# Tokens laid out per core from 128 ahead of its own, with six steps of the second attention placed among the feed-forward units

## What was changed

The host lays the 1024 tokens out for each core in an order of its own, turned so that they begin 128 ahead of the core's first token; the core's own tokens are then always blocks 1 and 2. Mask, rotation tables and the flag for the sequence's start are made per core, and the ends of the halo wrap. The queries come from one projection of the first half's tokens, and the weights and sums that picked them (`own_w`, `select_rows`) are gone. `x_tok` has nine slots: the units are slots 0 to 3, 7 and 8, and 4 to 6. Slot 4 is block 0 a second time, now with the token ahead of its first one; unit 0 has it for the token in front of the core's own. So the last unit has three blocks in place of two, and unit 0 gives keys of slots 1 to 3 alone, key blocks 0 to 2. Six steps (quads 0 and 1, key blocks 0 to 2) run as twelve halves of two heads each among units 1 and 2; ScalarE alone inverts in them. The sums of quad 1's early steps are set aside in `z_part` and added later by GpSimd. The loop has the 26 steps that are left, and the fillers ahead of it are gone.

```diff
-
-UNIT_BANKS = [(3, 4), (0, 1), (2, 3)]
+SLOT = [0, 1, 2, 3, 7, 8, 5, 6]
+SLOTS = BLK + 1
+UNITS = [(0, 4), (7, 2), (4, 3)]
+UNIT_AT = (0, 3, 0)
+FIRST_NORM = [(0, 4), (7, 2), (5, 2)]
+FX_BLOCKS = [(0, 4), (4, 2), (6, 2)]
+KEYS = [(0, 3, 1), (3, 2, 7), (5, 3, 4)]
+KEY_BLOCKS = [1, 2, 3, 4, 5, 0, 6, 7]
+KEY_AT = (0, 3, 0)
...
+QUERY_BANK = 2
+EARLY = [(1, 0), (1, 1), (1, 2), (0, 0), (0, 1), (0, 2)]
+EARLY_BANK = 1
+LATE = [(0, kb) for kb in range(3, BLK)] + [(1, kb) for kb in range(3, BLK)] + [(q, kb) for q in (2, 3) for kb in range(BLK)]
+QUAD_ENDS = [s for s, (q, kb) in enumerate(LATE) if kb == BLK - 1]
 WARM_END = (2, 7, 2)
 QSEL = 3
+STEPS_B = len(LATE)
 
...
+        order = (first - P + np.arange(NT)) % NT
+        keys = order.reshape(BLK, P)[KEY_BLOCKS].reshape(-1)
...
+        maps.append({**shared, "x": x, "mask": band_mask(order), "rest": pack(REST, {**whole, **own})})
...
                 g.wait_ge(kt_cleared, (par + 1) * (AHEAD[0] - 2))
+            g.wait_ge(xt_ev, 1)
+            g.tensor_copy(xT[:, HALO + NT:], xT[:, HALO:2 * HALO]).then_inc(halo_kept, 1)
+            g.wait_ge(xt_ev, 2)
+            g.tensor_copy(xT[:, 0:HALO], xT[:, NT:NT + HALO]).then_inc(halo_kept, 1)
...
+            def unit_features(u, *quads):
 
                 g.wait_ge(b_v, u + 1)
                 g.wait_ge(b_rot, u + 1)
-                features(0, *UNITS[u])
+                for quad in quads:
+                    features(quad, *KEYS[u][:2])
...
-            def select_rows():
-
-                per = OWN // P
-                mine = lambda quarter: R["mine"][:, quarter:quarter + 1]
-                part = lambda quarter: x_tok[:, quarter * per - 1:(quarter + 1) * per, :]
-                g.wait_ge(f_out, len(UNITS))
-                g.wait_ge(f_kps, len(UNITS))
-                g.tensor_scalar(xq[:], part(1), mine(1), None, ALU.mult).then_inc(xq_sel_step, 1)
-                for step, quarter in enumerate((2, 3)):
-                    g.tensor_scalar(xq_part, part(quarter), mine(quarter), None, ALU.mult).then_inc(xq_sel_step, 1)
-                    g.wait_ge(xq_sel_step, 2 * step + 2)
-                    g.tensor_tensor(xq[:], xq[:], xq_part, ALU.add).then_inc(xq_sel_step, 1)
-                    g.wait_ge(xq_sel_step, 2 * step + 3)
-                g.tensor_scalar(xq_part[:, 1:], x_tok[:, 0:per, :], mine(0), None, ALU.mult).then_inc(xq_sel_step, 1)
-                g.wait_ge(xq_sel_step, 6)
-                g.tensor_tensor(xq[:, 1:], xq[:, 1:], xq_part[:, 1:], ALU.add).then_inc(xq_sel_step, 1)
-                g.wait_ge(xq_sel_step, 7)
-                g.tensor_tensor(xq[:], xq[:], R["bout"].unsqueeze(1).broadcast_to([P, QSEL, E]), ALU.add).then_inc(xq_sel, 1)
+            def own_rows():
+
+                g.wait_ge(f_out, 1)
+                g.tensor_tensor(xq, x_tok[:, 0:QSEL], R["bout"].unsqueeze(1).broadcast_to([P, QSEL, E]), ALU.add).then_inc(xq_sel, 1)
...
+                if pair // 2 == EARLY[0][0]:
+                    g.tensor_tensor(z_sb[:, pair % 2, :], z_sb[:, pair % 2, :], z_part[:, pair % 2, :], ALU.add).then_inc(z_joined, 1)
+                    g.wait_ge(z_joined, pair % 2 + 1)
                 g.tensor_tensor(g_sb[:, pair % 2, :], z_sb[:, pair % 2, :], rqx[:, pair, :], ALU.mult).then_inc(g_done, 1)
...
-            g.wait_ge(s_added, NC * NP_)
-            for quarter in range(QUARTERS):
-                for k, w in enumerate((R["wqkv"][:, 0:E], R["wq_swap"])):
-                    ins_ = g.tensor_scalar(own_w[:, quarter, k], w, R["mine"][:, quarter:quarter + 1], None, ALU.mult)
-            ins_.then_inc(own_w_done, 1)
+            mask_queries(0)
             rotation(0)
-
             g.wait_ge(pv_ps, NC * NS)
-            first_features(0)
-            rotation(1)
-            first_features(1)
+            unit_features(0, 1, 0)
             turn_queries()
-            rotation(2)
-            first_features(2)
-            mask_queries(1)
-            g.wait_ge(f_mixd, 2 * (len(UNITS) - 1))
+            mask_queries(2)
+            mask_queries(3)
+            g.wait_ge(f_kps, 2)
             g.memset(o_t[:, 0:P - 1], 0.0).then_inc(cleared, 1)
             g.memset(g_pad[:, :, 0:P - 1], 0.0).then_inc(cleared, 1)
-            features(1, 0, BLK)
-            mask_queries(2)
-            mask_queries(3)
-            for pair in range(NP_ - 2):
-                gather(pair)
-                if pair % 2 and pair // 2 + 2 < QUADS:
-                    features(pair // 2 + 2, 0, BLK)
-                if pair == 1:
-                    select_rows()
+            own_rows()
+            rotation(1)
...
-
-                first, n, _, tokens = unit_rows(u)
-                t.wait_ge(f_tev, u + 1)
+            def gate_key_mixed():
+
+                n = UNITS[2][1]
+                t.wait_ge(f_edge, 4)
                 t.wait_ge(weights_ready, 2)
-                for k in range(n):
+                for k, b in enumerate((0, BLK - 2, BLK - 1)):
                     for back in range(2):
-                        col = 1 - back + tokens.start + k * P
-                        mm = t.matmul(ps[:, UNIT_BANKS[u][0], k * P:(k + 1) * P], fx[:, col:col + P], mixed_w[:, 0, back, :],
+                        mm = t.matmul(ps[:, UNIT_BANKS[2][0], k * P:(k + 1) * P], fxb[:, b, 1 - back:1 - back + P], mixed_w[:, 0, back, :],
                                       start=(back == 0), stop=(back == 1))
                 mm.then_inc(f_rps, 1)
-                for back in range(2):
-                    mm = t.matmul(ps[:, UNIT_BANKS[u][1], 0:n * P], mixed_w[:, 1, back, :], fx[:, 1 - back + tokens.start:1 - back + tokens.stop],
-                                  start=(back == 0), stop=(back == 1))
+                for cols, rows in ((slice(0, P), slice(0, 1)), (slice(P, n * P), slice(BLK - 2, BLK))):
+                    for back in range(2):
+                        mm = t.matmul(blocks(ps[:, UNIT_BANKS[2][1], cols]), mixed_w[:, 1, back, :], fxb[:, rows, 1 - back:1 - back + P],
+                                      start=(back == 0), stop=(back == 1))
                 mm.then_inc(f_kps, 1)
...
-            def project_queries(quarter):
-
-                for k in range(2):
-                    mm = t.matmul(ps[:, QUERY_BANKS[k], 0:NQ], own_w[:, quarter, k, :], x3[:, quarter * OWN:quarter * OWN + NQ],
-                                  start=(quarter == 0), stop=(quarter == QUARTERS - 1))
-                    if quarter == QUARTERS - 1:
-                        mm.then_inc(qp_ps, 1)
+            def project_queries(side):
+
+                w = (R["wqkv"][:, 0:E], R["wq_swap"])[side]
+                t.wait_ge(b_tev, 1)
+                if side:
+                    t.wait_ge(qp_neg, 1)
+                    t.wait_ge(qp_pos, 1)
+                t.matmul(ps[:, QUERY_BANK, 0:NQ], w, x3[:, P:P + NQ], start=True, stop=True).then_inc(qp_ps, 1)
+
+            def early_den(i):
+
+                step, pair = divmod(i, 2)
+                quad, kb = EARLY[step]
+                if i == 0:
+                    t.wait_ge(key_kept, 1)
+                    t.wait_ge(mq_first, 1)
+                    t.wait_ge(qp_swap, 1)
+                if quad in MQ_OF:
+                    t.wait_ge(mq_later, MQ_OF[quad])
+                need(t, e_ln, i)
+                for h in range(2):
+                    r = 2 * pair + h
+                    rows = slice(r * P // ROWG, (r + 1) * P // ROWG)
+                    mm = t.matmul(ps[:, EARLY_BANK + h, 0:NQ], kT[rows, kb * P:(kb + 1) * P], mq[rows, quad, :], start=True, stop=True)
+                mm.then_inc(e_den, 1)
+
+            def early_z(i):
+
+                step, pair = divmod(i, 2)
+                quad, kb = EARLY[step]
+                parks = quad == EARLY[0][0]
+                t.wait_ge(e_inv, i + 1)
+                t.wait_ge(wf_done, WF_OF[quad, 0])
+                if not parks and kb == 0:
+                    t.wait_ge(parked, pair + 1)
+                for h in range(2):
+                    r = 2 * pair + h
+                    mm = t.matmul(ps[h * D:(h + 1) * D, Z_BANKS[pair], 0:NQ], wf[:, quad % 2, r, kb].rearrange("p a d -> p (a d)"),
+                                  r_early[:, step, r, :], start=(kb == 0), stop=(parks and kb == 2))
+                if parks and kb == 2:
+                    mm.then_inc(zp_ps, 1)
...
+            weigh_values(c, 5)
+            values_out(c, 0, range(NP_, H))
+            project_queries(0)
+            project(0)
+            weigh_values(c, 6)
+            values_out(c, 1)
+            project_queries(1)
+            weigh_values(c, 7)
+            turn_keys(0)
+            t.wait_ge(x1_done, 3)
+            values_out(c, 2, range(NP_))
+            t.wait_ge(b_v, 1)
+            turn_in(1)
+            values_out(c, 2, range(NP_, H))
+            early_den(0)
+            values_out(c, 3, range(NP_))
+            gate_key(1)
+            early_den(1)
+            values_out(c, 3, range(NP_, H))
+            early_z(0)
+            value(1)
```

(197 more changed lines are left out.)

306 lines of the change are left out of this document (146 added, 160 removed).

## What the kernel has to compute

```python
def _L0_attn_a_ref(x, W_q, W_k, W_v, content_bias, relative_bias, W_rel, b_rel, W_o, b_o):
    H, D, WINDOW, INF = 16, 64, 32, 10000.0
    ...
    content_logits = jnp.einsum('bthd,bThd->bhtT', q + content_bias, k)
    rel_keys = enc[idx] @ W_rel + b_rel
    relative_logits = jnp.einsum('bthd,Ttd->bhtT', q + relative_bias, rel_keys)
    attn = (content_logits + relative_logits) * (1.0 / jnp.sqrt(jnp.float32(HID)))
    band = (jnp.abs(i[:, None] - i[None, :]) <= WINDOW // 2).astype(attn.dtype)
    attn = attn + -INF * (1.0 - band)
    p = jax.nn.softmax(attn, axis=-1)
    out = jnp.einsum('bhtT,bThd->bthd', p, v).reshape(b, t, HID)
    return out @ W_o + b_o

def _L0_attn_b_ref(x, w_qkv, b_qkv, w_out, b_out):
    ...
    q = jax.nn.elu(q) + 1
    k = jax.nn.elu(k) + 1
    rot_q, rot_k = apply_rope(q), apply_rope(k)
    attn_num = jnp.einsum('bhid,bhjd->bhij', rot_q, rot_k)
    attn_denom = jnp.einsum('bhid,bhjd->bhij', q, k)
    out = jnp.einsum('bhij,bhjd->bhid', attn_num / attn_denom, v)
    ...
    return out @ w_out + b_out

def _L0_ffn_ref(x, W_r, W_k, W_v, mu_r, mu_k):
    x_prev = jnp.concatenate([jnp.zeros((B, 1, C), x.dtype), x[:, :-1, :]], axis=1)
    xr = mu_r * x + (1.0 - mu_r) * x_prev
    xk = mu_k * x + (1.0 - mu_k) * x_prev
    r = jax.nn.sigmoid(jnp.einsum('btc,dc->btd', xr, W_r))
    k_act = jnp.square(jax.nn.relu(jnp.einsum('btc,dc->btd', xk, W_k)))
    return r * jnp.einsum('btc,dc->btd', k_act, W_v)

# x: (2, 1024, 128) float32
x = x + _L0_attn_a_ref(_layernorm(x), ...)
x = x + _L0_ffn_ref(_layernorm(x), ...)
x = x + _L0_attn_b_ref(_layernorm(x), ...)
x = x + _L0_ffn_ref(_layernorm(x), ...)
```

## Where the time went without the edit

| | before |
|---|---|
| time, median of 3 runs | 227.45 us (226.38 to 228.94) |
| profiled execution's own time | 225.79 us |
| span of its slowest core | 224.0 us |
| busy share PE, DVE, ACT, POOL | 95%, 69%, 60%, 48% |
| end of the banded attention's last `values_out` | about 136 us |
| fillers (L600) between there and the first `den` | x6 1.46, x2 0.59, x2 0.59, x3 0.81 us |
| first `den` (PE L939) starts | 150.17 us |
| last `z` (PE L978) in the chain | 208.04 to 209.93 us |
| reciprocals (DVE L1553) | x32, the first at 151.20 us |

### One profiled run, no edit

The page is one execution under the profiler, slowest core; times in us unless marked ns, Lnnn a source line. Parts: engine busy times, 40 slices in busy tenths (PEclk is TensorE's granted clock), DMA queues, the critical chain, the costliest instruction groups (busy, mean ns, idle before and its releaser), DMA issues.

```text
span 224.0 us, 5019 instructions; the slowest of 8 cores (223.0 to 224.0 us)
## 1 busy us (share of the span) xinstructions
PE 212.9 (95%) x2007; PEld 145.4 (65%) x2007; DVE 154.0 (69%) x265; ACT 134.3 (60%) x226; POOL 106.7 (48%) x138
## 2 busy tenths in 40 slices
PE   7979999899999999999999998998999999999994
PEld 2665567686899976767799995853444444444553
DVE  6672669993522078889854536679999899899443
ACT  2415567576611048997742243439999799798440
POOL 4202139988178013555870910093998998020000
PEclk9999999999999999999999999999999999999999
DMA  5959699925999000000000000000060000000000
GB/s 136 295 146 245 143 264 302 213 48 184 199 222 146 4 0 3 0 3 0 4 3 0 0 0 3 1 0 3 24 163 28 0 3 0 0 3 0 3 1 23
DMA packets 12694, 15.77 MB, mean 70 GB/s; under 512 B 864, under 2 KB 9600, under 8 KB 12288
## 3 DMA queue, kind: packets, MB, share of 16 engines
q1 hardware_dynamic: 12672, 15.46, 28.0%
HBM read 12.49 MB, written 2.97 MB: 69 GB/s over the span
## 4 chain that ended last, share of the span: by engine, by line
PE 65%; ACT 15%; DVE 11%; issue 4%; POOL 4%; DVEq 0%; ACTq 0%
PE ps L729 13%; PE ps L978 7%; PE ps L719 6%; ACT arena L1225 6%; ACT arena L1230 6%; PE ps L939 5%; PE ps L666 5%; PE ps L662 5%; PE ps L683 4%; PE ps L631 4%; PE ps L600 3%; PE ps L697 2%; PE ps L985 2%; DVE sm L1352 1%; POOL sm L455 1%
## 5 line engine op out<-in xcount | busy, mean ns | idle before, releaser
L1553 DVE RECIPROCAL arena<-ps 128x257 f32<-128x257 f32 x32 | 54.5, 1754 | 4.0 <-PE ps L939 4.0
L978 PE MATMUL ps<-arena,pt 128*64 128x257 f32 x256 | 34.6, 392 | 0.0
L455 POOL TENSOR_TENSOR sm<-sm,mx 128x512 f32<-128x512 f32 x16 | 16.7, 1044 | 30.0 <-DVE mx L1356 29.8
L729 PE MATMUL ps<-wvo,arena 128*128 128x128 f32 x256 | 31.0, 277 | 0.0
L729 PEld LDWEIGHTS ps<-wvo,arena 128*128 128x128 f32 x256 | 29.5, 192 | 0.8
L1225 ACT ACTIVATE arena<-ps 128x771 f32<-128x771 f32 x32 | 26.0, 813 | 5.3 <-PE ps L939 5.3
L1230 ACT ACTIVATE arena<-arena 128x771 f32<-128x771 f32 x32 | 27.1, 846 | 0.8
L978 PEld LDWEIGHTS ps<-arena,pt 128*64 128x64 f32 x256 | 15.6, 136 | 15.0 <-issue 9.7
L939 PE MATMUL ps<-xw,kbuf 32*128 32x257 f32 x256 | 22.9, 427 | 1.5 <-ACT arena L1225 1.4
L1369 DVE COPY arena<-ps 128x512 f32<-128x512 f32 x16 | 10.9, 689 | 19.1 <-PE ps L719 19.1
L450 POOL TENSOR_TENSOR rm<-rm,mask 128x512 f32<-128x512 f32 x12 | 13.5, 1149 | 20.8 <-DMA rm<-relative 20.8
(11 more groups left out here) (188 smaller groups left out, 356.9 us busy)
## 6 DMA issues: line engine op xcount, KB each, us to landing
rm<-relative SPq DMA_DIRECT2D x12, 256.0 KB, 5.7
xw<-normalised SPq DMA_DIRECT2D x4, 512.0 KB, 10.4
relative<-fbuf SPq DMA_DIRECT2D x6, 264.0 KB, 3.1
rest_in<-in_rest SPq DMA_DIRECT2D x1, 1543.5 KB, 15.9
band<-in_band SPq DMA_DIRECT2D x1, 1028.0 KB, 8.4
xw<-rotated SPq DMA_DIRECT2D x8, 128.5 KB, 2.9
rm<-relative SPq DMA_DIRECT2D x8, 128.0 KB, 3.6
arena<-in_value SPq DMA_DIRECT2D x1, 1024.0 KB, 10.8
```

What stands on the lines that cost most here:

```text
L455: g.tensor_tensor(sm[:, n % 2], sm[:, n % 2], over_window, ALU.subtract).then_inc(sub_done, 1)
L729: mm = t.matmul(ps[:, Y_BANKS[c * 2 + k // 2], (k % 2) * P:(k % 2 + 1) * P], zh[:, h, k * P:(k + 1) * P], wvo[:, h, :], start=(h == 0), st ...
L978: mm = t.matmul(ps[h * D:(h + 1) * D, Z_BANKS[pair], 0:NQ], wf[:, quad % 2, r, jb].rearrange("p a d -> p (a d)"), r_buf[:, jb, r, :], star ...
L1553: d.reciprocal(r_buf[:, s % BLK, ACT_ROWS, :], ps[:, DVE_BANKS[s % 2], 0:NQ]).then_inc(r_dve, 1)
```

## On the chip

New time over old: 1.060, so slower.

| | before | after |
|---|---|---|
| time, median (runs) | 228.19 us (4) | 241.20 us (4; 240.34 to 243.71) |
| ratio | | 1.060, 95% interval 1.049 to 1.071 |
| mean over 8 cores, profiled execution: first `den` of the loop starts | 149.8 us | 171.6 us |
| first to last `den` | 57.3 us (32 steps) | 48.1 us (26 steps) |
| last `den` to the end | 16.5 us | 18.3 us |

The kernel is 6% slower. In some runs the cores of one die were slower; ratios and intervals leave such runs out, the medians in microseconds do not. The three parts are +21.8, -9.2 and +1.8 us. The forecast had +6.5, -9 and 0: the loop gave what was expected, the stretch ahead of it cost 15 us more.

What follows compares the result with a forecast made beforehand. VectorE, TensorE and ScalarE were taken as nearly level in the loop's steps, with room in the stretch before. Six steps removed -10.5, later first denominator +6.5, slower loop start +1.5: -2.5 us, giving 224.9 us, range 221 to 228.5.

Steps and rivals of the forecast that it cites:

- The loop: Second attention's steps: six of 32 removed, 6 x 1.75 = 10.5 us less; the loop's own start about 1.5 us more.
- The stretch ahead of the loop: Units 1 and 2, before the second attention's steps: first denominator at 156.7 us, 6.5 us later.
- Fillers counted as time that the change frees: Before the first denominator: TensorE loses 13 fillers, 3.45 us.
- Early steps as work for idle engines: Before the loop: twelve half inversions add 14.5 us to ScalarE, early steps 6 x 1.67 = 10 us to TensorE.
- The layout, taken as 2 us for a third block less the queries: TensorE before the loop: last unit's third block adds about 2 us; query projections, 3.9 us for 16, shrink to about 1.
- The closing part: Closing feed-forward, after the loop: should cost the same.
- The way to the other side: Last unit's chain, behind early inversions on ScalarE: ten links 0.5 us later each, 229.5 us; slower by over 1%: 0.13.
- The inversion's estimate: ScalarE's early half inversions: two thirds of 771-column times, 0.54 + 0.57 us, with a fixed part some 1.2 us each.

## Review

### Why the prediction was wrong

The forecast was 224.9 us against 227.45 before, a gain of 2.5; measured were 241.2 us, a loss of 6.0% (4.9 to 7.1). The step that failed is the first denominator of the loop, put 6.5 us later from ScalarE's added work; it came 21.8 us later. Point by point:

**The loop: right.** Forecast was -10.5 us for six steps of 1.75 us of reciprocal, and +1.5 for a slower start, -9 in all. From first to last denominator the profiled kernels take 57.3 and 48.1 us, -9.2. The start costs about what was seen ahead: in a kernel with the new layout, all 32 steps in the loop and the start's old order put back, this time fell from 58.6 to 56.8 us.

**The stretch ahead of the loop: wrong, and here lies the outcome.** The first denominator is 21.8 us later (149.8 to 171.6 us, mean of eight cores). The main cause is that this stretch is a serial chain of links from engine to engine, each of which works in order, and little of what was added to it was hidden. Three terms were mis-sized. The new layout alone moved the first denominator by 6.6 us, the early steps by 9.4 more, and the clock that fell without fillers by 5.7 more, 21.7 together:

- *Fillers counted as time that the change frees (-3.45 us).* They held the clock. In the changed kernel TensorE waits 1.65 us without them, and later 0.63, 0.85 and 0.41 us; the granted clock falls from 1.00 to 0.50, the lower of its two levels (1.2 in place of 2.4 GHz), near 144 us and again near 160 us. Four sums of the early steps then take 1.13 in place of 0.66 us. With fillers put back the first denominator came 5.7 us earlier and the time went from 6.0% to 3.8% over the kernel before. The kernel before without its fillers shows the same fall and is 2.1% slower. The Trainium skill, page "TensorE: Matmul & The Clock Gate", Part 1, states the same two levels, and that the default state is the throttled one, which activity releases; the traces agree, with 1.00 in the busy stretches and 0.50 behind the waits.
- *Early steps as work for idle engines.* They were put at 14.5 us of ScalarE and 10 us of TensorE; ScalarE was idle more than half of the stretch and TensorE's own time was partly filler, so a large part was taken as free. ScalarE's 14.8 us were sized well. TensorE's were not: the 10 us came from the loop's 1.67 us a step, but the early denominators and sums took 8.4 and 7.6 us at full clock, 16.0. A half step of two heads takes four matmuls 0.70 us of denominators, and the loop does eight of them, four heads, in 0.72. So TensorE alone does more ahead of the loop than the 10.3 us by which the early steps shorten it (58.6 to 48.3). Between two kernels of the new layout, both with fillers, the early steps move the first denominator from 156.5 to 165.9 us, +9.4. The loss is 4.6% (4.0 to 5.2) without them and 3.8% (3.2 to 4.3) with them, and these overlap; on cores whose mean clock stayed at 0.998 or more the mean span is 231.7 us without and 232.3 with them. So at full clock moving six steps gains nothing. Both engines share in the 9.4 us: with inversions of one column of 257 on ScalarE the start is 3.6 us earlier. The rest, 5.8 us, is by subtraction TensorE's early work together with the handing over between the engines; no run took that work away alone. It stands in TensorE's queue between the chain's links, which slip by 2.4, 5.6, 8.1 and at last 10.2 us, and three sums are left over after the last projection.
- *The layout, taken as 2 us for a third block less the queries.* Alone it puts the first denominator at 156.5 us, 6.6 later, and makes the kernel 4.6% slower. Seven of its eight cores have a short fall of the clock on the way; on the one without, the first denominator is 4.9 us later. On that core the slip against the kernel before is 2.2 us at the last unit's mixed projections (141.2 against 139.0 us) and 5.0 us by its second transpose (150.9 against 145.9), and hardly changes from there. With two blocks in the last unit again the start is 1.7 us earlier, so that block was sized well. The queries, 3.9 us in 16 instructions, became 1.2 in 4, but they had run between links, while the new ones run ahead of the last values, which end about 2 us later. What the other microseconds of the layout are was not tried and stays open.

**The closing part: wrong by 1.8 us.** It was put at no change and takes 18.3 in place of 16.5 us, in every kernel with the new layout. The traces show where: the last outputs now come one step nearer the end, after the last denominators, and ScalarE's copy of them (L1356) waits 2.24 us, with the last logarithm, inversion and sums behind it. First ScalarE's row, then the chain that ended last:

```profile
223.35 0.37 ACT L1356 COPY fbuf<-ps 128x257 f32<-128x257 f32 x1 [2.24 <-PE ps L1073]
...
222.68 0.65 PE ps L1073 x2
223.35 0.37 ACT fbuf L1356
223.72 0.72 ACT arena L1298
224.47 0.85 ACT arena L1303
225.32 0.04 issue
225.37 0.49 PE ps L1040 x2
```

In the chain before, TensorE goes from its last outputs (206.76) through the last denominators (207.39) and sums (208.04) to the joining of the outputs (210.00) with no such wait. From the last denominators to the joining it is 2.6 us before and 4.4 us after (221.01 to 225.37), which is the 1.8 us. This is read from the traces; no run undid it.

**The way to the other side: half right.** It was named as ten links late by 0.5 us each behind early inversions, 229.5 us in all (added to the 6.5 us they make 11.5 and not 11, so 229.9). Links did slip, but ScalarE's inversions account for 3.6 us of it, what is left has TensorE's own early work in it, and the clock was not thought of.

The inversion's estimate held: 0.60 us for a logarithm of 514 columns and 0.63 for the exponential, 1.23 against 1.2. The Trainium skill, page "ScalarE: Activation LUTs", section "What ACT_TABLE_LOAD costs", gives 186 ns and 0.833 ns a column for an instruction with immediate scale and bias, by its figures an estimate of 0.61 us; the trace agrees, with 0.60 and 0.63.

### What to carry to other kernels

An engine's idle share in a serial stretch is not room as such: here 10.3 us left the loop and 9.4 came back ahead of it. Ask for each piece which link of the chain stands behind it in the same queue, and whether it fits into the wait before that link. Price a piece in the form in which it will run: two heads at a time cost TensorE 16.0 us where four at a time were reckoned at 10. Here matmuls on idle data held the clock; when they go, look at the granted clock behind every wait that stays, and try the kernel before without its fillers first.

### What was not expected of the hardware

On the slowest core of the changed kernel a wait of 1.65 us of TensorE was followed by 6 to 7 us at half clock, and waits of 0.21, 0.63, 0.85 and 0.41 us by 13 to 14 us of it. These five waits are 3.75 us; with the fillers back the start came 5.7 us earlier. Cores that run the same code fare unlike: with fillers put back core 4 still fell to 0.50 near 146 us after a wait of 0.53 us, and core 0 had the same wait and did not. From the last unit's first transpose to the first denominator they take 25.1 and 23.4 us.
